# Batches 5 to 7 of a fused attention and mixture-of-experts kernel: VectorE adds the causal mask while it takes the row maxima

## The diff under test

In batches 5, 6 and 7 the first pass has three units for each group of heads (row tiles 4; 3 and 1; 2) in place of six. Units of tile 4 and of tiles 3 and 1 use 32 array rows for each head and hold four banks, and the mask products are gone. VectorE adds the mask (`causal`, zeros followed by the triangle) and takes the maximum in one instruction for each head and row tile, writing the masked scores back to PSUM. Batches 0 to 4 keep the first pass as it was. The lists of steps of all engines are written anew for all batches. Some tiles of the start now lie in `got`, which is used only later, and GpSimd's first steps change places.

```diff
+ROW_BATCHES = (5, 6, 7)
+RUNITS = [(4,), (3, 1), (2,)]
+RPARTS = [(0, (0, 1)), (0, (2, 3)), (1, (0, 1)), (1, (2, 3)), (2, (0, 1, 2, 3))]
...
 TENSOR_ORDER = """
-    T1.0.0@7 QKV.0.1@7 QKV.0.0@6 BT.0.0@5 T1.1.0@7 TK.0.0@6 TQ.0.0@7 QKV.1.0@5 TK.0.1@6 TQ.0.1@4 QKV.1.1@7
...
+    BT.0.0@0 T1.0.0@1 QKV.0.0@2 QKV.0.1@3 T1.1.0@2 TK.0.0@3 TK.0.1@2 QKV.1.0@1 QKV.1.1@0 TQ.0.0@3 TQ.0.1@2
...
-def banks_of(kind, n, place):
-
+def banks_of(kind, b, n, place):
+
+    if kind == "M" and b in ROW_BATCHES and n % NU < 2:
+        return [(at + k, 2 * (n % NU) + m) for m, at in enumerate(halves(place)) for k in range(2)]
+    if kind == "M" and b in ROW_BATCHES:
+        return [(place, len(RPARTS) - 1), (place + 1, len(RPARTS) - 1)]
...
-        future = sb("future", [P, P], BF16)
+        causal = sb("causal", [P, T], BF16)
+        future = causal[:, T - P:T]
...
-            pool.wait_ge(var1_ready, 1)
-            inverse_deviations(0).then_inc(rstd_ready, 1)
-            link(pool.memset(future[:], 0.0))
-            pool.affine_select(out=future[:], in_=future[:], compare_op=ALU.is_ge, fill=NEG, base=0,
+            link(pool.memset(causal[:], 0.0))
+            pool.affine_select(out=future, in_=future, compare_op=ALU.is_ge, fill=NEG, base=0,
                                pattern=[[-1, P]], channel_multiplier=1)
             link(pool.memset(vext[:], 0.0))
             pool.memset(vext[:, :, :, HD:HD + 1], 1.0)
             pool.memset(onesb[:], 1.0)
+            pool.wait_ge(var1_ready, 1)
+            inverse_deviations(0).then_inc(rstd_ready, 1)
+            pool.wait_ge(xn_ready, 1)
...
+            def take_masked_maxima(b, n):
+
+                g, (unit, heads) = n // NU, RPARTS[n % NU]
+                dve.wait_ge(m_scores, nth("M", b, NU * g + unit))
+                if (b, n) in OPENS_MAXIMA:
+                    dve.wait_ge(m_parts, nth("PT", b - 1, g))
+                place, at = PLACE["M", b, NU * g + unit], 0
+                for tiles in RUNITS[unit]:
+                    for r in heads:
+                        if unit < 2:
+                            src = one(halves(place)[r // 2] + r % 2)[:, at:at + P * tiles]
+                        else:
+                            src = unit_view(place, 2)[:, r, :]
+                        ins = dve.tensor_tensor_reduce(out=src, in0=src, in1=causal[:, T - P * tiles:T],
+                                                       scale=-1.0, scalar=-NEG, op0=ALU.add, op1=ALU.min,
+                                                       accum_out=negmax[:, g, 0, tiles - 1, r:r + 1])
+                    at += P * tiles
+                ins.then_inc(m_taken, 1)
...
+            def row_max_scores(b, n, place):
+
+                g, tiles = n // NU, RUNITS[n % NU]
+                pe.wait_ge(kpad_loaded[key_place(b, g)], times_padded(b, g // 2))
+                pe.wait_ge(qst_ready, nth("QE", b, g // 2))
+                keys, queries = kpad[:, key_place(b, g), g % 2], qst[:, key_place(b, g), g % 2]
+                if tiles == (2,):
+                    dst = unit_view(place, 2)
+                    for r in range(R):
+                        ins = mm(dst[:, r, :], queries[:, P:2 * P], keys[:, r, 0:2 * P],
+                                 start=opens_bank(2, r), stop=True, skip_group_check=True)
+                else:
+                    at = 0
+                    for t in tiles:
+                        for r in range(R):
+                            rows = slice(W * r, W * r + W)
+                            ins = mm(one(halves(place)[r // 2] + r % 2)[:, at:at + P * t], queries[rows, P * t - P:P * t],
+                                     keys[rows, r, 0:P * t], start=(at == 0), stop=True, skip_group_check=True)
+                        at += P * t
+                ins.then_inc(m_scores, 1)
...
             def wait_taken(unit):
 
                 kind, b, n, part = unit
-                if kind == "M":
+                if kind == "M" and b in ROW_BATCHES:
+                    pe.wait_ge(m_taken, nth("MX", b, n // NU * NU + part))
+                elif kind == "M":
                     pe.wait_ge(m_taken, nth("MX", b, n))
```

More of the change, by code:

```diff
@@ L73 @@
[L73 to L77, removed]
@@ new lines @@
+    M.1.1@6 TM.0.0@2 E.0.2@2 M.1.0@4 E.0.1@62 M.1.2@4 M.0.19@6 E.0.0@2 TM.0.2@6 M.1.3@2 M.1.10@4 E.0.4@6
+    PV.0.0@2 E.0.3@60 TM.0.3@3 M.1.9@4 TP.0.0@2 TK.2.1@3 M.1.7@6 M.1.6@4 M.1.4@0 TQ.2.0@2 PV.0.1@6 M.1.8@4
+    E.0.8@0 M.1.12@2 E.0.11@6 TQ.2.1@4 M.1.23@5 M.1.17@0 E.0.7@62 TP.0.1@1 M.1.15@4 M.1.16@6 M.1.14@0 E.0.6@42
+    TM.1.0@6 M.1.20@4 M.1.13@0 E.0.10@26 PV.0.2@4 M.1.21@2 E.0.9@60 TP.0.2@5 TM.1.1@4 M.1.19@2 M.1.22@6 M.1.18@4
+    E.1.2@0 PV.0.3@2 E.1.1@6 M.2.8@4 M.2.11@3 QKV.3.0@2 TP.0.3@4 QKV.3.1@5 T1.4.0@3 TO.0.0@4 M.2.7@0 E.1.3@26
@@ new lines @@
+    PJ.0.0@4 M.2.5@5 E.1.5@2 M.2.10@0 M.2.4@6 E.1.0@24 TM.1.2@0 M.2.2@2 M.2.3@6 M.2.9@4 TK.3.0@1 PV.1.0@0
+    E.1.4@64 TM.1.3@1 TP.1.0@0 M.2.6@2 M.2.1@4 T2.0.0@1 TK.3.1@0 E.1.8@6 RL.0.0@1 H.0.0@4 E.1.7@62 H.0.2@5
+    H.0.3@1 PV.1.1@0 M.2.0@2 RK.0.0@5 M.2.23@4 H.0.1@1 M.2.12@6 TP.1.1@0 TQ.3.0@1 M.2.21@2 Y.0.0@5 Y.0.3@5
+    M.2.20@6 E.1.11@2 M.2.18@0 TQ.3.1@4 M.2.19@6 Y.0.1@5 M.2.13@0 E.1.6@62 M.2.17@4 Y.0.2@5 E.1.10@60 TM.2.0@4
+    M.2.15@2 M.2.14@4 M.2.22@6 E.1.9@2 PV.1.2@4 E.2.0@62 M.2.16@0 TP.1.2@5 PV.1.3@4 M.3.2@2 E.2.2@0 TM.2.1@5
@@ new lines @@
+    M.3.5@4 M.3.1@6 E.2.5@2 QKV.4.0@5 QKV.4.1@4 T1.5.0@2 E.2.3@60 TP.1.3@3 M.3.11@2 M.3.3@0 M.3.9@4 TO.1.0@3
+    M.3.4@6 PJ.1.0@2 E.2.1@4 TM.2.2@3 M.3.0@6 M.3.7@4 M.3.8@2 M.3.10@0 TK.4.0@6 PV.2.0@7 E.2.4@42 TM.2.3@6
+    TP.2.0@7 E.2.8@0 M.3.6@4 TK.4.1@6 T2.1.0@7 E.2.7@2 RL.1.0@4 H.1.0@5 H.1.1@4 H.1.3@7 M.3.13@2 M.3.23@5
+    M.3.19@0 M.3.17@7 PV.2.1@4 RK.1.0@6 H.1.2@7 TP.2.1@4 M.3.12@2 E.2.6@60 Y.1.0@4 Y.1.2@4 M.3.20@2 TM.3.0@5
+    M.3.15@6 Y.1.1@4 M.3.18@0 M.3.16@2 E.2.11@6 TQ.4.1@5 Y.1.3@4 E.2.10@60 M.3.14@2 M.3.21@4 TQ.4.0@6 M.3.22@2
@@ new lines @@
+    E.2.9@40 TM.3.1@7 PV.2.2@6 E.3.0@20 PV.2.3@7 E.3.2@4 E.3.5@2 M.4.5@6 TP.2.2@7 QKV.5.1@4 E.3.4@20 M.4.11@5
+    TP.2.3@6 QKV.5.0@7 M.4.6@0 E.3.1@42 TO.2.0@6 M.4.9@2 T1.6.0@7 M.4.10@4 PJ.2.0@6 E.3.3@20 TM.3.3@7 M.4.0@4
+    TK.5.0@6 M.4.4@0 TK.5.1@7 M.4.1@2 M.4.2@4 PV.3.0@6 M.4.7@0 M.4.3@2 M.4.23@4 M.4.8@6 TM.3.2@5 TP.3.0@0
+    M.4.17@1 E.3.8@4 PV.3.1@0 E.3.7@46 M.4.15@2 TP.3.1@1 T2.2.0@0 M.4.14@4 TQ.5.1@2 TQ.5.0@3 M.4.22@6 E.3.6@40
+    H.2.3@2 H.2.0@3 M.4.13@6 TM.4.0@4 H.2.2@5 M.4.16@0 H.2.1@6 RL.2.0@4 M.4.12@2 PV.3.2@5 E.3.10@60 E.3.11@2
@@ new lines @@
+    Y.2.0@4 E.4.2@6 Y.2.1@4 M.4.19@2 RK.2.0@5 TP.3.2@0 Y.2.2@4 E.3.9@26 TM.4.1@1 Y.2.3@4 M.4.18@0 M.4.20@2
+    E.4.0@46 M.4.21@0 E.4.1@24 M.5.8@6 M.5.2@0 PV.3.3@2 TM.4.2@3 M.5.7@64 E.4.5@0 TP.3.3@2 QKV.6.0@3 E.4.3@60
+    QKV.6.1@2 TO.3.0@0 T1.7.0@1 E.4.4@64 TM.4.3@0 PJ.3.0@3 PV.4.0@6 M.5.0@24 E.4.8@0 M.5.14@6 M.5.20@4 TQ.6.0@0
+    PV.4.1@1 TP.4.0@0 M.5.1@62 TP.4.1@1 E.4.11@4 T2.3.0@0 E.4.9@24 RL.3.0@0 H.3.3@1 H.3.0@6 H.3.2@7 H.3.1@0
+    TK.6.1@1 M.5.18@42 TK.6.0@6 Y.3.0@7 RK.3.0@0 Y.3.3@7 Y.3.2@7 E.4.10@2 Y.3.1@7 M.5.19@64 E.4.6@20 M.5.6@4
@@ new lines @@
+    TQ.6.1@6 PV.4.3@7 E.4.7@2 TM.5.0@6 TP.4.3@4 TM.5.1@5 M.5.13@26 E.5.5@4 M.5.12@20 PV.4.2@4 E.5.2@6 M.6.2@2
+    QKV.7.0@5 E.5.1@60 TP.4.2@4 QKV.7.1@2 TO.4.0@3 E.5.0@60 TM.5.2@4 PJ.4.0@5 E.5.4@2 M.6.8@6 M.6.1@24 TK.7.0@0
+    PV.5.0@1 M.6.0@46 E.5.8@0 TP.5.0@2 T2.4.0@3 E.5.3@6 TM.5.3@2 RL.4.0@3 E.5.7@4 H.4.0@2 H.4.1@3 H.4.2@0
+    M.6.14@6 PV.5.1@1 RK.4.0@3 M.6.20@4 TQ.7.0@2 H.4.3@0 CT.0.0@1 E.5.11@6 TP.5.1@3 Y.4.0@2 Y.4.3@2 Y.4.2@2
+    E.5.10@64 Y.4.1@2 TK.7.1@0 E.5.9@64 E.5.6@60 TM.6.0@3 M.6.7@24 PV.5.3@6 M.6.6@40 TQ.7.1@7 TP.5.3@6 PV.5.2@2
@@ new lines @@
+    E.6.0@60 M.7.8@4 TP.5.2@3 TM.6.1@2 E.6.2@6 E.6.1@40 TO.5.0@3 M.7.2@6 XT.0.0@2 E.6.5@4 PJ.5.0@3 E.6.4@60
+    HB.0.0@2 PV.6.0@3 M.6.19@64 HB.0.1@0 XT.0.1@1 YB.0.0@2 TP.6.0@3 YB.0.1@2 M.6.13@46 HB.0.2@0 T2.5.0@1
+    HB.0.3@3 XT.0.2@2 YB.0.2@0 H.5.2@1 H.5.0@3 H.5.3@2 XT.0.3@1 M.6.18@64 YB.0.3@0 HB.0.4@1 HB.0.5@6 H.5.1@7
+    M.6.12@42 RL.5.0@1 XT.0.4@0 YB.0.4@6 HB.0.6@7 E.6.3@42 TM.6.3@0 YB.0.5@6 TM.6.2@7 YB.0.6@1 E.6.8@6 HB.0.7@0
+    Y.5.0@4 Y.5.3@4 Y.5.2@4 HB.0.9@5 RK.5.0@6 HB.0.8@7 YB.0.7@1 PV.6.1@0 M.7.1@62 XT.0.6@5 Y.5.1@4 XT.0.5@1
@@ new lines @@
+    YB.0.8@0 HB.0.10@1 YB.0.9@0 HB.0.11@5 M.7.20@6 HB.0.12@4 E.6.7@2 YB.0.10@5 YB.0.11@5 M.7.14@6 HB.0.13@4
+    XT.0.7@5 YB.0.12@0 E.6.11@2 HB.0.15@1 TP.6.1@5 HB.0.14@6 XT.0.8@7 YB.0.13@0 E.6.9@64 YB.0.14@1 YB.0.15@1
+    HB.0.16@0 XT.0.9@1 E.6.6@62 HB.0.17@1 E.6.10@24 XT.0.10@6 HB.0.18@7 PV.6.2@6 PV.6.3@2 M.7.19@4 YB.0.16@3
+    YB.0.17@3 TP.6.3@2 HB.0.19@4 HB.0.20@5 XT.0.11@3 M.7.0@6 YB.0.18@4 TP.6.2@5 YB.0.19@4 HB.0.21@6 M.7.7@2
+    XT.0.12@7 YB.0.20@5 TO.6.0@4 YB.0.21@5 PJ.6.0@4 HB.0.22@6 M.7.13@20 HB.0.23@7 HB.0.24@4 YB.0.22@5 YB.0.23@5
@@ new lines @@
+    HB.0.25@4 TM.7.0@2 YB.0.24@3 E.7.2@6 XT.0.13@2 YB.0.25@3 T2.6.0@2 HB.0.26@5 HB.0.27@4 XT.0.14@3 RL.6.0@2
+    M.7.6@60 H.6.3@3 YB.0.26@2 YB.0.27@2 HB.0.28@3 H.6.2@6 H.6.1@7 XT.0.15@2 H.6.0@5 HB.0.29@3 YB.0.28@4
```

(58 more changed lines are left out.)

244 lines of the change are left out of this document (76 added, 168 removed).

## The computation

```python
x = x + attention(layernorm(x))
x = x + moe(layernorm(x))

# attention
scores = einsum('bhtd,bhsd->bhts', q3, k3) * scale + q_on_dir[..., :, None] * k_on_dir[..., None, :]
scores = where(tril, scores, -inf)
out = softmax(scores) @ v                 # then @ wo

# moe, 8 routed experts, the best 2 of each token, and one shared expert
shared = gelu(x @ Wfc_s + bfc_s) @ Wproj_s + bproj_s
routed = sum over e of (gelu(x @ Wfc[e] + bfc[e]) @ Wproj[e] + bproj[e]) * gate[:, e]
```

## The kernel as it stood

| what | before |
| --- | --- |
| time, median of 3 runs | 597.17 us |
| profiled execution: its own time / its span | 598.69 us / 596.8 us |
| TensorE matmul (PE) busy | 550.3 us (92%) |
| VectorE (DVE) busy | 435.2 us (73%) |
| ScalarE (ACT) busy | 389.3 us (65%) |
| GpSimd (POOL) busy | 333.8 us (56%) |
| mean granted clock of TensorE | 0.997 |
| chain that ended last | PE 58%, DVE 15%, issue 7%, DMA 7%, ACT 6%, others less |
| score products of the first pass, all batches | 512, 116.0 us busy |
| mask products, all batches | 512, 96.4 us busy |
| VectorE's maxima, all batches | 192, 193.2 us busy |

### Profiler output for the unedited kernel

The page is one execution under the profiler, slowest core; times in us unless marked ns, Lnnn a source line. Parts: engine busy times, 40 slices in busy tenths (PEclk is TensorE's granted clock), DMA queues, the critical chain, the costliest instruction groups (busy, mean ns, idle before and its releaser), DMA issues.

```text
span 596.8 us, 15943 instructions
## 1 busy us (share of the span) xinstructions
PE 550.3 (92%) x5318; PEld 420.7 (70%) x5318; DVE 435.2 (73%) x1147; ACT 389.3 (65%) x687; POOL 333.8 (56%) x434
## 2 busy tenths in 40 slices
...
DMA packets 62430, 99.49 MB, mean 167 GB/s; under 512 B 9020, under 2 KB 47840, under 8 KB 61920
## 3 DMA queue, kind: packets, MB, share of 16 engines
...
...
## 4 chain that ended last, share of the span: by engine, by line
PE 58%; DVE 15%; issue 7%; DMA 7%; ACT 6%; SPq 3%; POOL 3%; DVEq 0%; POOLq 0%; ACTq 0%
PE banks L1432 10%; PE banks L1519 8%; PE banks L1391 8%; PE banks L1511 7%; PE banks L1342 7%; DVE negmax L1071 6%; PE banks L1489 4%; DMA xblk<-xs 3%; ACT probs L929 3%; PE banks L1393 3%; PE banks L1494 3%; PE banks L1413 2%; DMA ys<-yblk 2%; PE banks L1361 2%; PE banks L1405 1%
## 5 line engine op out<-in xcount | busy, mean ns | idle before, releaser
L1071 DVE TENSOR_REDUCE negmax<-banks 128x2 f32<-128x768 f32 (+3 forms) x192 | 193.2, 1038 | 34.7 <-PE banks L1393 34.2
L929 ACT ACTIVATE probs<-banks 128x1024 f32<-128x1024 f32 x160 | 154.7, 1025 | 29.0 <-PE banks L1413 20.4
L796 POOL TENSOR_SCALAR_AFFINE_SELECT probs<-probs 128x512 f32<-128x512 f32 x128 | 81.9, 640 | 146.1 <-ACT probs L929 140.2
L967 ACT ACTIVATE hblk<-banks,wcur 128x128 f32<-128x128 f32 x340 | 94.8, 383 | 63.4 <-PE banks L1511 60.1
L1391 PE MATMUL banks<-kpad,qst 128*128 128x256 bf16 (+3 forms) x512 | 116.0, 303 | 5.8 <-DVE negmax L1071 2.3
L1393 PE MATMUL banks<-future,identb 128*128 128x128 bf16 x512 | 96.4, 221 | 0.0
L1511 PE MATMUL banks<-xblkT,wcur 128*128 128x128 f32 x680 | 89.7, 278 | 4.4 <-issue 1.4
L1519 PE MATMUL banks<-wcur,hblk 128*128 128x128 f32 x680 | 90.1, 278 | 0.7 <-ACT hblk L967 0.7
L1511 PEld LDWEIGHTS banks<-xblkT,wcur 128*128 128x128 f32 x680 | 81.9, 192 | 9.7 <-issue 3.9
L1519 PEld LDWEIGHTS banks<-wcur,hblk 128*128 128x128 f32 x680 | 82.2, 192 | 4.4 <-issue 3.5
L822 POOL DMA_INDIRECT xs<-x2n,row x64 | 64.0, 1000 | 36.7 <-issue 27.9
...
## 6 DMA issues: line engine op xcount, KB each, us to landing
...
```

What stands on the lines that cost most here:

```text
L796: pool.affine_select(out=v, in_=v, compare_op=ALU.is_ge, fill=0.0, base=0, pattern=[[0, R], [1, P]], channel_multiplier=-1).then_inc(maske ...
L929: nc.scalar.activation(probs[:, g % 2, heads[0]:heads[-1] + 1, at:at + P * sum(EUNITS[unit])], src, ACT.Exp).then_inc(exp_done, 1)
L967: ins = nc.scalar.activation(hblk[:, k % 3, q, :], one(PLACE["HB", g, s])[:, P * q:P * q + P], ACT.Gelu_apprx_tanh, bias=wcur[:, k % NW, 2 ...
L1071: dve.tensor_reduce(negmax[:, g, 0, tiles - 1, heads[0]:heads[-1] + 1], unit_view(PLACE["M", b, n], tiles), AX.X, ALU.max, negate=True).th ...
```

## A guess before measuring

TensorE was taken to set the pace in the changed first pass; of 23 us less work there, 13 us was counted on to reach the end, with VectorE's added 19 us mostly off the path: 584 us, range 571 to 598.

## Measured

Run time went up by 1.8%.

The changed kernel takes 609.68 us (median of 4 runs, 609.16 to 610.4), against 598.29 us for the kernel before (median of 4 runs): a ratio of 1.0183, with a 95% interval of 1.0153 to 1.0214.

The account below looks back on a forecast made before the run.

Parts of the forecast that it names:

- The arithmetic, from which the forecast expected 13 us: Batches 5 to 7: of 23 us taken off TensorE, 13 us, a little over half, would reach the end.
- where the changed first pass runs, TensorE sets the pace: From 300 to 360 us TensorE is busy 58.93 of 60 us, VectorE 38.69, DMA share 0.68.
- VectorE's extra work: Maxima of 12 groups: 6.2 us becomes about 7.8 us each, 19 us in all, mostly off the path except batch 5.
- The saving on TensorE (23 us): First pass, 12 groups: masks gone and 32-row score products, some 1.9 us less per group, 23 us in all.
- the 0.40 us assumed: Tiles 3 and 1: eight 32-row products of 384 and 128 columns occupy TensorE for only 0.40 us.
- The rival that the prediction named: Four-bank units: TensorE waits half a microsecond or more in each of 24, as much in untouched batches; 603 us; slower 0.13.

Follow-up runs that it names:

- the lists alone: Against the kernel before: new step lists, three units per group with four banks, tiles in `got` and GpSimd's new first steps, but the arithmetic of before; 615.21 us, ratio 1.0303.

## Review

### Why the prediction was wrong

The forecast was 584 us, range 571 to 598; the changed kernel takes 609.68 us, 1.8% more than before. The main cause of the loss is the newly written lists of steps (with the three units for each group that they are written for), which the forecast had put into its sum at no cost. With the arithmetic of before in the new lists the kernel takes 615.21 us, 3.0% or 16.2 us more than the kernel before. With the changed arithmetic the lists cost less, but still 1.0%: 603.91 us (a ratio of 1.0087) in the old lists, 609.68 us (1.0183) in the new ones. The arithmetic, from which the forecast expected 13 us, costs 0.9% in the old lists and saves 1.2% in the new ones.

- **The step that failed first: "where the changed first pass runs, TensorE sets the pace".** It was read from one window, 300 to 360 us, in which TensorE was busy for 58.93 of 60 us. More than half of the maxima concerned (38 of 72 reductions) lie between 240 and 335 us in the kernel before, and the first expert block comes at 316.3 us. With the changed arithmetic in the old lists, TensorE was busy there for 82.4 us in place of 90.9 us, and the first expert block came no sooner, but 5.7 us later. VectorE largely took over the pace: it went from 75 to 81 us of 95, TensorE's waits for its maxima from 0.2 to 6.1 us, and the masked maxima are 29% of the chain that ended last in that stretch. The forecast had said that VectorE's extra work would not stay off the path in batch 5, but gave it no price. That VectorE's maxima make up the whole 0.9% is read from these waits; no run took them away in the old lists. The Trainium skill says that matmul busy time is not a good measure of how close a kernel is to roofline and advises MFU and the share of weight loads (Perfetto Trace Analysis, Identifying the Most-Contended Engine). In this trace the two shares do differ: in that stretch the weight loads were busy for 63.5 of 95 us while matmuls showed 90.9 us; how close the kernel is to roofline no run here shows.
- **The saving on TensorE (23 us) was real as work and hardly paid.** Eight products of tiles 3 and 1 advance TensorE by 0.21 us, less than the 0.40 us assumed, and the masks are gone from it. In the new lists masks and 32-row products together bring 1.2% (from 1.0303 to 1.0183), about 7 us; in the old lists they bring a loss of 0.9%.
- **The term left out: the lists.** What the runs show of their cost lies in SyncE's list. It issues copies of cleared rows and of the weight table ahead of keys that TensorE needs next; one such issue takes 6.01 us, TensorE stands for 4.4 us at 160 us, in batches whose arithmetic is untouched, and then runs at half clock (granted clock 0.50, 1.2 of 2.4 GHz). With SyncE's old order put back up to the first expert block, and nothing else, the change takes 602.82 us: a ratio of 1.0086 in place of 1.0183, so about 6 us of the loss of 11 us. That is as much as the new lists cost with the changed arithmetic. Moving only the keys of that stall ahead made a longer stall later and took 623.78 us.
- **The rival that the prediction named, banks of four held for half a microsecond or more in 24 units and as much in the untouched batches (603 us),** is not borne out as the main loss. In the change's trace TensorE's products wait for the masked maxima 3.3 us in all, not the 12 us that half a microsecond in each of 24 units would make. For the reductions of batches 0 to 4 they wait 8.9 us, where the kernel before has 3.6 us for those of all batches; no run shows what that is worth. With SyncE's early order put back these waits are as long, and the 6 us are won all the same.
- **The way the loss reaches the end.** The first expert block is the work that fills TensorE later on. It comes at 316.3 us before, 335.4 us with the lists alone, 338.7 us with the change and 327.9 us with SyncE's early order put back. Behind it the change needs 269.9 us to the end in place of 280.5 us. The lists alone need 276.7 us there, so 6.8 of the 10.6 us are the arithmetic's, in the new lists; in the old lists it gains nothing there either (281.5 us). That TensorE sets the pace behind the first block is thus borne out only in the new lists.
- **VectorE's extra work (19 us) was sized well:** 15 us. In the new lists, left out altogether with the masks, it brings the time only to 606.90 us, a ratio of 1.0140.

What stays open: why the lists cost 3.0% with the arithmetic of before and 1.0% with the changed one, and how much of the 3.0% is SyncE's order. Only SyncE's list was exchanged. The attention steps of batches 0 to 5 end later throughout (ScalarE's copy of batch 1's heads at 143.2 us in place of 124.6, of batch 4's at 290.7 in place of 267.8), also with SyncE's early order put back (142.8 and 283.0 us), and which list delays them was not tried. That the change with SyncE's early order and the changed arithmetic in the old lists come to the same 0.9% is not shown to have one cause.
